# Earlier start of the late layers: linear layer one step after its products, weight preparation spread over steps 1 to 8

**Profiler page.** One profiled execution on the slowest core, in us unless ns is written; L12 is line 12 of the kernel. 1 busy time (PEld: TensorE's weight loads), 2 busy tenths in 40 slices (PEclk: granted clock), 3 DMA queues, 4 the chain that ended last, 5 costly groups with the idle time before them and its releaser, 6 DMA issues.

```text
span 177.0 us, 4637 instructions
## 1 busy us (share of the span) xinstructions
PE 142.9 (81%) x1819; PEld 108.8 (61%) x1819; DVE 134.3 (76%) x299; ACT 102.4 (58%) x230; POOL 103.9 (59%) x111
## 2 busy tenths in 40 slices
PE   0099766899979586669896997999799998886995
PEld 0084443524956446439693966687586857686994
DVE  6199659699995958769697999587989969765152
ACT  3003334583684838586677778585867868581231
POOL 0777777777777777777777777777777200001000
PEclk9999999999965876999999999999999999999999
DMA  5812816133111111311111122111112200101000
GB/s 159 288 38 44 306 22 190 43 75 97 35 23 26 30 24 28 83 38 33 22 34 23 35 60 68 22 30 26 30 26 60 61 2 6 38 2 40 0 0 0
DMA packets 6259, 9.59 MB, mean 54 GB/s; under 512 B 2687, under 2 KB 3794, under 8 KB 6110
## 3 DMA queue, kind: packets, MB, share of 16 engines
q0 software_dynamic: 3392, 3.45, 9.8%
q1 hardware_dynamic: 2488, 5.08, 9.2%
q10 hardware_dynamic: 358, 0.77, 1.5%
HBM read 8.01 MB, written 0.00 MB: 45 GB/s over the span
## 4 chain that ended last, share of the span: by engine, by line
POOL 43%; PE 21%; issue 16%; DMA 7%; ACT 6%; DVE 4%; SPq 1%; ACTq 0%; DVEq 0%
POOL g_sb L253 43%; PE psW L338 5%; ACT Zs L591 3%; DMA g_sb<-in_table,row_id 3%; PE psB L307 3%; DMA ids_sb<-in_ids 2%; PE psZ L322 2%; PE psB L358 2%; PE psG L280 2%; PE psZ L399 1%; PE psU L295 1%; PE psT L399 1%; DVE B L759 1%; DMA Zt<-Zs 1%; PE psW L380 1%
## 5 line engine op out<-in xcount | busy, mean ns | idle before, releaser
L253 POOL DMA_INDIRECT g_sb<-in_table,row_id x104 | 102.4, 985 | 31.7 <-issue 31.4
L591 ACT ACTIVATE Zs<-psZ 32x264 f32<-32x264 f32 x60 | 37.0, 617 | 1.7 <-PE psZ L322 0.7
L759 DVE TENSOR_TENSOR B<-psB,bias 128x512 f32<-128x512 f32 x32 | 20.6, 685 | 17.2 <-PE psB L307 17.2
L563 ACT ACTIVATE sqB<-B 128x512 f32<-128x512 f32 x32 | 19.6, 632 | 21.9 <-DVE B L759 21.9
L295 PE MATMUL psU<-wsi_x,g_sb 128*128 128x192 f32 (+4 forms) x128 | 22.5, 321 | 9.3 <-DVE g_sb L752 9.3
L295 PEld LDWEIGHTS psU<-wsi_x,g_sb 128*128 128x128 f32 x128 | 20.2, 200 | 12.5 <-DVE g_sb L752 11.7
L307 PE MATMUL psB<-U,ws_g 64*128 64x512 f32 x64 | 20.0, 703 | 7.4 <-ACT U L557 7.3
L777 DVE TENSOR_TENSOR T<-B,rB 128x512 f32<-128x512 f32 x32 | 22.1, 692 | 1.1
L280 PEld LDWEIGHTS psG<-gram,sT 128*128 128x128 f32 x104 | 13.7, 202 | 13.8 <-ACT sT L544 10.0
L766 DVE TENSOR_REDUCE ssB<-sqB 128x16 f32<-128x512 f32 x32 | 21.6, 677 | 0.1
L280 PE MATMUL psG<-gram,sT 128*128 128x128 f32 x104 | 16.8, 303 | 0.7 <-ACT sT L544 0.7
(11 more groups left out here) (131 smaller groups left out, 208.5 us busy)
## 6 DMA issues: line engine op xcount, KB each, us to landing
g_sb<-in_table,row_id POOLq DMA_INDIRECT x104, 2.5
wl_sb<-in_wl SPq DMA_DIRECT2D x1, 1280.0 KB, 5.6
w_sb<-in_w SPq DMA_DIRECT2D x2, 512.0 KB, 5.1
w_sb<-in_w SPq DMA_DIRECT2D x1, 768.0 KB, 4.3
small_sb<-in_small SPq DMA_DIRECT2D x1, 615.5 KB, 6.4
dense_sb<-in_dense ACTq DMA_DIRECT2D x1, 512.0 KB, 3.5
Zt<-Zs SPq DMA_DIRECT2D x3, 80.0 KB
Zt<-Zs SPq DMA_DIRECT2D x3, 70.0 KB
```

Of the source, the lines that this page charges most:

```text
L253: pool.indirect_dma_start(g_sb[:, k, h * DSP:(h + 1) * DSP], None, table, bass.IndirectOffsetOnAxis(row_id[:, 2 * k + h:2 * k + h + 1], 0) ...
L563: act.activation(sqB[:, h, :], B[:, h, :], ACT.Square).then_inc(B_squared, 1)
L591: act.activation(to, product, ACT.Copy).then_inc(Z_kept, 1)
L759: dve.tensor_tensor(B[:, h, :].rearrange("p (s j) -> p s j", j=PROJ), psB[h][:, :].rearrange("p (s j) -> p s j", j=PROJ), bias[:, :].rearr ...
```

**Timings so far.**

| quantity | value |
|---|---|
| median time, three runs | 178.33 us (178.2 to 178.84) |
| profiled execution: its own time / span | 178.82 us / 177.0 us |
| busy PE / DVE / ACT / POOL | 142.9 / 134.3 / 102.4 / 103.9 us |
| chain that ended last: POOL gathers (L253) / issue | 43.1% / 16.5% |
| linear layer of blocks 0 to 2 (L338) | 14.8 us in 120 passes of TensorE |
| gathers (L253) | 104, mean 985 ns busy |

**Computes.**

```python
x = LN(dense_t @ Wd.T) * gd + bd                                  # 512 x 128
y = LN(einsum('bnd,ed->bne', e, Ws)) * gs + bs                    # 512 x 26 x 128
y = LN(einsum('bne,pn->bep', y, Wsi)) * gsi + bsi                 # 512 x 128 x 32
T = concat([x[:, None, :], swapaxes(y, 1, 2)], axis=1)            # 512 x 33 x 128
Z = einsum('bnd,bmd->bnm', T, T)                                  # 512 x 33 x 33
z = (LN(Z[:, TRIL_I, TRIL_J] @ Wl.T) * gl + bl) * (column < 384)  # 512 x 512
h = concat([z, dense_t], axis=1)                                  # 512 x 768
h = max(h @ W_top1 + b_top1, 0)
h = max(h @ W_top2 + b_top2, 0)
out = h @ W_top3                                                  # 512 x 1
```

**Patch.** LINEAR goes from step 6 to step 5, so the late work of each block is one step earlier, and block 2 has its variance and first top layer inside the steps. Repacking of blocks 0 to 2 is issued as five transfers on SyncE and two on ScalarE, instead of seven on SyncE. EARLY, the part of the linear layer at j = 0, goes from 12 to 10 of 20 matmuls. Block 2's second top layer is placed before the last block's linear layer instead of behind its first top layer. In the preparation, the column sums and the scaling of wl go from VectorE to ScalarE in pieces (steps 1 to 4), w1_g from ScalarE to VectorE, `shift_part` is cut in two, and `bias_part` and what follows it come a step later.

```diff
...
-LINEAR = BU + 2
+LINEAR = BU + 1
...
-EARLY, ALL = 12, FLIN // P * CW
+EARLY, ALL = 10, FLIN // P * CW
 FIRST_IDS = 2 * NEW[0][1]
...
         wl_sum = sb("wl_sum", [P, CW])
-        wl_mean = sb("wl_mean", [P, CW])
+        wl_off = sb("wl_off", [P, CW])
         mstat = sb("mstat", [P, 6])
...
         psL, psV, psF, psO = [psZ, psT], psU, psB, [psG, psT]
-        psS = [psH, psH, psG]
...
+
+        by_sync, by_act = (0, 2, 3, 5, 6), (1, 4)
+
         block = ctx.enter_context(nc.Block())
...
                     sp.wait_ge(fills, 4)
-                for q in range(7):
+                for q in by_sync:
                     relay(sp, b, q, 0, 2, d_zt[b])
...
                 if lo == 0:
-                    pe.wait_ge(d_zt[b], 7 * 16)
+                    pe.wait_ge(d_zt[b], 16 * len(by_sync))
+                    pe.wait_ge(d_zt_act, 16 * len(by_act) * (b + 1))
                     if b:
...
                 pe.wait_ge(W_squared, b + 1)
-                if b == 0:
-                    pe.wait_ge(bz_ready, 1)
-                elif b < LAST - 1:
+                if b:
                     pe.wait_ge(h1_scaled, b)
                 else:
-                    pe.wait_ge(A_mul, UNITS)
+                    pe.wait_ge(bz_ready, 1)
                 for f in range(FLIN // P):
-                    mm = pe.matmul(psS[b][:, 0:BS], ones_sb[:, :], z_sq[:, f * BS:(f + 1) * BS], start=(f == 0),
+                    mm = pe.matmul(psH[:, 0:BS], ones_sb[:, :], z_sq[:, f * BS:(f + 1) * BS], start=(f == 0),
                                    stop=(f == FLIN // P - 1))
...
                 pe.wait_ge(zT_ready, b + 1)
-                if b < LAST - 1:
-                    pe.wait_ge(W_sd, b + 1)
-                else:
-                    pe.wait_ge(h1_scaled, b)
+                pe.wait_ge(W_sd, b + 1)
                 if b == 0:
-                    pe.wait_ge(w1_ready, 1)
+                    pe.wait_ge(w1_ready, KZ)
                 for f in range(K1):
...
                 pe.wait_ge(d_zt[LAST], 10 * 16)
-                pe.wait_ge(d_zt_act, 2 * 16)
+                pe.wait_ge(d_zt_act, 2 * 16 * BLOCKS)
                 pe.wait_ge(d_zt_pool, 2 * 16)
...
+                output(LAST - 1)
                 sums_of_squares(0)
...
                 top1(LAST, 3, psF[1][:, BS:2 * BS]).then_inc(h1_f[1], 1)
-                layer2(LAST - 1)
-                pe.wait_ge(W_sd, LAST)
+                pe.wait_ge(W_sd, BLOCKS)
+                pe.wait_ge(A_mul, UNITS)
                 for k in range(K1):
...
                             mm.then_inc(h2_f[f], 1)
-                output(LAST - 1)
                 for k in range(K2):
...
-            def shift_part():
-                pe.wait_ge(am_ready, 1)
-                pe.wait_ge(hd_ready, 3)
-                pe.wait_ge(d_wl, 16)
-                for jj in range(CW):
+            def shift_part(lo, hi):
+                if lo == 0:
+                    pe.wait_ge(am_ready, 1)
+                    pe.wait_ge(hd_ready, 3)
+                    pe.wait_ge(d_wl, 16)
+                for jj in range(lo, hi):
                     mm = pe.matmul(psW[0:NA, :], am[0:KL, jj, :], wl_sb[0:KL, jj, :], start=(jj == 0),
                                    stop=(jj == CW - 1))
-                mm.then_inc(m_done, 1)
+                if hi == CW:
+                    mm.then_inc(m_done, 1)
...
                     x_sum()
-                    shift_part()
+                    shift_part(0, 2)
                 if t == 2:
+                    shift_part(2, CW)
+                if t == 3:
                     bias_part()
...
                     linear(b, 0, EARLY)
-                if late and j == 1 and t < UNITS - 1:
+                if late and j == 1:
                     variance(b)
...
             inner(UNITS - 1)
-            variance(LAST - 1)
-            layer1(LAST - 1)
+            layer2(LAST - 1)
             last_block()
...
                     if b >= 2:
-                        act.wait_ge(d_zt[b - 2], 7 * 16)
+                        act.wait_ge(d_zt[b - 2], 16 * len(by_sync))
+                        act.wait_ge(d_zt_act, 16 * len(by_act) * (b - 1))
                 to, product = z_places(u, gq)
...
                     act.wait_ge(W_recip, b)
-                bank = psS[b] if b < LAST else psV
+                bank = psH if b < LAST else psV
                 act.activation(zsd[:, :], bank[:, 0:BS], ACT.Sqrt, bias=eps_c[:, :], scale=1.0 / FLIN).then_inc(W_sd, 1)
...
                     rows_out(t + 1)
-                if t == 3:
-                    act.wait_ge(m_shift, 1)
-                    act.wait_ge(wl_scaled, 1)
-                    act.activation(wl_g[0:NA, 0, :], psW[0:NA, :], ACT.Identity, bias=m_off[0:NA, :],
-                                   scale=g_i[0:NA, :]).then_inc(m_kept, 1)
+                if late and j == 0:
+                    act.wait_ge(Z_kept, 4 * BU * (b + 1))
+                    for q in by_act:
+                        relay(act, b, q, 0, 2, d_zt_act)
                 if late and j == 3:
...
                     deviation_a(t + 1)
-                if late and j == 1 and t < UNITS - 1:
+                if late and j == 1:
                     squares_w(b)
...
                         deviation_b(t, 1)
-                        squares_w(b)
                     keep_z(t - 1, 1)
...
                                    ACT.Identity, bias=one_row[EXTRA:EXTRA + 2, :]).then_inc(x1_ready, 1)
-                if t == 2:
-                    act.wait_ge(d_w1, 16)
-                    for k in range(KZ):
-                        last = act.activation(w1_g[:, k, :], w1_sb[:, k, :], ACT.Copy, scale=gl_c[:, k:k + 1])
-                    last.then_inc(w1_ready, 1)
-                if 4 <= t < 4 + K1:
-                    f = t - 4
-                    if f == 0:
-                        act.wait_ge(hd_ready, K1)
-                        act.wait_ge(bz_ready, 1)
+                if t == 1:
+                    act.wait_ge(d_wl, 16)
+                for jj in {1: (0, 1), 2: (2, 3, 4)}.get(t, ()):
+                    act.activation(wl_g[:, jj, :], wl_sb[:, jj, :], ACT.Identity,
+                                   accum_out=wl_sum[:, jj:jj + 1]).then_inc(wl_summed, 1)
+                if t == 3:
+                    act.wait_ge(w_prep, 7)
+                for jj in {3: (0, 1), 4: (2, 3, 4)}.get(t, ()):
+                    act.activation(wl_g[:, jj, :], wl_sb[:, jj, :], ACT.Identity, bias=wl_off[:, jj:jj + 1],
+                                   scale=gg[:, jj:jj + 1]).then_inc(wl_scaled, 1)
+                if t == 4:
+                    act.wait_ge(m_shift, 1)
+                    act.wait_ge(wl_scaled, CW)
+                    act.activation(wl_g[0:NA, 0, :], psW[0:NA, :], ACT.Identity, bias=m_off[0:NA, :],
+                                   scale=g_i[0:NA, :]).then_inc(m_kept, 1)
+                if t == 5:
+                    act.wait_ge(hd_ready, K1)
+                    act.wait_ge(bz_ready, 1)
+                for f in {5: (0, 1), 6: (2,), 7: (3,)}.get(t, ()):
                     act.activation(hd[:, f, :], hd[:, f, :], ACT.Identity, bias=b1_z[:, f:f + 1]).then_inc(hd_biased, 1)
...
             keep_z(UNITS - 1, 1)
+            relu1(LAST - 1)
             act.wait_ge(Z_kept, 4 * UNITS)
-            for q in (1, 4):
+            for q in by_act:
                 relay(act, LAST, q, 1, 2, d_zt_act)
-            deviation_w(LAST - 1)
-            relu1(LAST - 1)
+            relu2(LAST - 1)
             for g in range(2):
...
                                ACT.Relu).then_inc(h1T_f[g], 1)
-            relu2(LAST - 1)
             act.wait_ge(h2_f[0], 1)
...
                 late = 0 <= b < LAST
+                if t == 3:
+                    dve.wait_ge(wl_summed, CW)
+                    dve.scalar_tensor_tensor(out=wl_off[:, :], in0=wl_sum[:, :], scalar=-1.0 / FLIN, in1=gg[:, :],
+                                             op0=ALU.mult, op1=ALU.mult).then_inc(w_prep, 1)
                 if late and j == 2:
...
                     add_hd(b)
-                if t == 2:
+                if t == 3:
                     dve.wait_ge(m_done, 1)
...
                                       ALU.mult).then_inc(m_shift, 1)
-                if t == 3:
+                if t == 4:
                     dve.wait_ge(bz_done, 1)
...
                     keep_zT(b)
-                if t == 1:
-                    dve.wait_ge(d_wl, 16)
-                    dve.tensor_reduce(wl_sum[:, :], wl_sb[:, :, :], AX, ALU.add).then_inc(wl_summed, 1)
-                    dve.wait_ge(wl_summed, 1)
-                    dve.tensor_scalar(wl_mean[:, :], wl_sum[:, :], 1.0 / FLIN, None, ALU.mult).then_inc(wl_summed, 1)
-                if t == 2:
-                    dve.wait_ge(wl_summed, 2)
-                    for jj in range(CW):
-                        last = dve.tensor_scalar(wl_g[:, jj, :], wl_sb[:, jj, :], wl_mean[:, jj:jj + 1],
```

(12 more changed lines are left out.)

**After the run.** Slower: a run takes 6.7% more time than it did.

The changed kernel takes 190.75 us (median of 10 runs, 189.52 to 194.05), the kernel before 178.05 us on the same chips; the ratio is 1.067 (95% interval 1.062 to 1.072). The profiled execution took 191.66 us, its span is 189.8 us. The changed kernel is 12.7 us slower, where 0.6 us faster was forecast. In some executions a kernel takes over 1.5% more than in its fastest; the medians include them, the ratios do not.

What follows compares the result with a forecast made beforehand. The prediction took the gathers to pace the kernel until the last slot at 141.8 us; early gain, lost slack, a lighter step 14 and the end's changes summed to about -0.6 us, so 177.7 us, range 175.9 to 179.9.

Steps and rivals of the forecast that it cites:

- The repacking was reckoned at 5.1 us: Block 2: last products in Zs at 134.4 us, Zt whole some 5.1 us after, at 139.5 us.
- the landing, 1.9 us as predicted: End of the repacking: 1.9 us to landing, after about 3.2 us to the start of the last of five transfers.
- the next mix was put 7.5 us behind the last product: Block 2: 20 passes, 2.4 us, after Zt is whole; next mix at about 142 us in place of 140.2.
- The early part should gain 2 to 3 us.: Step 4's mix, which waited 2.21 us for VectorE: 2 to 3 us gained, perhaps 1 us let through to step 13.
- The gathers pace this kernel, so early savings are lost and what counts is behind the last gather.: Last slot lands at 141.8 us; time saved before is mostly lost again, the 35 us behind it count.
- The way to the other side: TensorE stands for repacking in steps 5, 9, 13, over 1.5 us each, early gain swallowed: 179.8 us; slower had chance 0.29.
- 0.3 to 0.5 as forecast: At the end, VectorE scales and adds block 2 ahead of its last product copies: 0.3 to 0.5 us late.
- the second top layer in its new place: At the end, block 2's second top layer fills the wait for the last repacking: 0.3 us back.

**Why the prediction was wrong.**

**The main cause.** The changed kernel is 12.7 us slower, and the larger part is a wait: with the linear layer one step behind its products, TensorE stands still until the repacking has landed, and then works at half clock. When the first half of the linear layer of blocks 1 and 2 read the products of the block before, which had long landed, with all else in place, the time fell from 190.75 to 183.80 us, so this is 7.0 us; the two steps it stands in fell from 14.16 and 11.92 to 8.31 and 7.88 us. The second part is the spread preparation: with the step move undone and the preparation and the split of the transfers left, the kernel took 183.67 us against 178.71, 5.0 us. In that kernel some 3 us of these are the half clock, since matmuls of ones in TensorE's idle time brought it to 180.60 us; the other 2 us or so match the step in which ScalarE's added work delays U, its copy of the mix that the projection reads (10.04 us against 8.18).

How the 12.7 us divide is less sure. The long stretch at half clock of the kernel with the step move undone, 67.3 to 87.8 us, is not in the changed kernel's profile: there the clock was back at 1.00 at 70.3 us, and step 6 began 2.0 us later than in the kernel before. By the step lengths of the profiled executions, 12.8 us apart, the two steps cost 9.9 us and everything ahead of step 6 2.0 us; by the totals it is 7.0 and 5.0 us. What the half clock costs the changed kernel ahead of step 6 was not shown.

**The repacking was reckoned at 5.1 us from the last product to the last landing.** This is the first step that failed. It took 7.1, 8.1 and 6.5 us (68.39 to 75.53, 104.28 to 112.34, 142.70 to 149.21). The issues were right, some 3 us to the last one's start in blocks 1 and 2; the failing term is the landing, 1.9 us as predicted and 5.03 and 3.48 as measured. With 2.4 us for the 20 passes the next mix was put 7.5 us behind the last product; it came 12.5 us behind it in block 1 and 10.3 in block 2. The 1.9 us came from the last block, whose transfers have half the bytes and meet no gather. The landing records of the kernel before had the answer, though no engine waited there: 8.2, 9.0 and 7.7 us for its seven transfers, of which the last one's landing was 3.1, 4.2 and 2.9 us. What makes it long stays open: it was 5.03 us with gathers in flight and 3.48 us when they had ended, but 3.1 us in block 0 of the kernel before, with gathers too, and no run varied size, gathers or the transfers issued just ahead alone. Putting all seven back on SyncE made the repacking 1.0 us longer (9.14 us against 8.11 from the first issue to the linear layer in step 9) and the kernel slower, 195.46 us: the split was a help. The Trainium skill, "DMA: Bandwidth & Descriptors", section "Rules for kernel authors", has it that spreading transfers over issuing engines saves issue time only; the trace agrees, as the last issue began 1.8 us sooner (3.03 us after the first, for 4.84) and the landing came only 1.0 us sooner.

**The clock was left out.** The prediction priced a wait at its length. In the step of block 1 TensorE was busy 0.31 of 4 us in the wait, and the granted clock then stood at 0.50: 20 passes took 4.64 us for 2.40. With the wait filled by matmuls the passes took 2.40 us, and the two steps 11.58 and 10.47 us. So of the 9.9 us in these steps 4.0 are the clock (14.16 - 11.58 and 11.92 - 10.47) and 5.9 the wait (11.58 - 8.31 and 10.47 - 7.88). The Trainium skill, "TensorE: Matmul & The Clock Gate", section "Why this matters for your kernels", warns that TensorE drops to half rate when it idles too long between bursts of matmuls; the trace agrees, with 0.50 behind the wait of 3.69 us and 1.00 when it was filled. The clock also fell without so long a wait: in the kernel with the step move undone idle times of 1.8 and 2.2 us in step 5 went with a clock at half for 20 us, until the linear layer came. With idle times of 1.8 and 2.0 us in the changed kernel's step 5 it was at half only from 66.9 to 70.3 us, so here the length of the idle time alone does not tell.

**"The early part should gain 2 to 3 us."** It did so up to step 4, which began at 57.6 us in place of 59.5. Then it was given back: step 6 began at 77.9 us in place of 75.9. The step that failed was to count what leaves VectorE and not where it arrives: three wl_g activations and one more, 3 us in all, stand on ScalarE directly ahead of U, for which TensorE waited 2 us. The rest of that step's added length is block 0's linear layer, which now stands in it: 20 passes of 2.47 us behind 0.70 us of waiting.

**"The gathers pace this kernel, so early savings are lost and what counts is behind the last gather."** True of the kernel before, but a pace that others set is a lower bound only. In the changed kernel TensorE waited for no gather after 41.5 us, so nothing caught the loss up.

**The way to the other side was named, and priced too low.** TensorE standing for the repacking in steps 5, 9 and 13 was called the strongest rival, at over 1.5 us each and 179.8 us in all. The waits were 0.70, 3.69 and 2.66 us, and the clock came on top. The linear layer's own place could not be moved for free either: with both halves in the following step the wait was gone, but that step was full (TensorE busy 11.4 of 11.5 us) and the kernel took 193.81 us.

**What was nearly right.** From the last mix to the end the kernel took 28.99 us against 28.58, a loss of 0.4 us; 0.0 to 0.2 us were forecast there. The last repacking landed 0.7 us later behind that mix, for 0.3 to 0.5 as forecast, and 0.3 us were won back behind it, as forecast for the second top layer in its new place.

**What to carry to other kernels.**

A slack of one step over a transfer is worth what the transfer takes in that place, with its size and its neighbours, so read its landing there and not from the one place where somebody waits for it. Price a new wait of TensorE with the clock: look at the granted clock in the stage behind waits of that length, since the matmuls behind it can cost nearly twice as much, 4.64 us for 2.40 here. Work moved to a less busy engine must also not stand ahead of something that TensorE waits for.

**What was not expected of the hardware.**

Matmuls that compute nothing made a kernel faster: 46 passes of ones in the idle time of two steps brought 183.67 us to 180.60. The first steps also differ from one execution to the next. Step 6 began at 77.9 us in the changed kernel's profile and at 81.0 and 81.1 us in those of two edits that leave the work ahead of it alone. The stretches at half clock lie in other places in each, and in the last of them 2.1 us of the difference were there at the first mix. So a gain of 4 us seen in two steps can show as 1 us in a total.
